# Batch norm on node partitions ahead of the second pass, and eight PSUM banks for the relation table

**Trace summary.** How to read it: one execution, slowest core, us unless ns; L and a number is a source line. 1 busy time by engine, 2 the same in 40 slices (tenths; PEclk the granted TensorE clock), 3 DMA queues, 4 the chain that set the end, 5 groups by cost and what they waited for, 6 DMA issues and landing times.

```text
span 4226.4 us, 87995 instructions
## 1 busy us (share of the span) xinstructions
PE 3697.7 (87%) x22310; PEld 2247.8 (53%) x22310; DVE 3652.1 (86%) x10286; ACT 3129.5 (74%) x7705; POOL 2952.5 (70%) x2940
## 2 busy tenths in 40 slices
PE   7999999999995767777777699999999988888887
PEld 5777777777773333333333255555555544444444
DVE  8999999999998999999999777777777768888886
ACT  7999999999994988888888444444444457777776
POOL 6666666666663777777777477777777757777775
PEclk9999999999997999999899799999999999999999
DMA  3222222222221222222222211111111111111111
GB/s 70 45 45 45 45 45 45 45 45 45 45 50 25 41 41 41 40 40 41 41 39 41 52 19 17 18 17 17 18 17 17 17 31 23 23 22 23 23 23 15
DMA packets 221436, 142.85 MB, mean 34 GB/s; under 512 B 74632, under 2 KB 220622, under 8 KB 221262
## 3 DMA queue, kind: packets, MB, share of 16 engines
q0 software_dynamic: 93824, 38.28, 11.7%
q1 hardware_dynamic: 92096, 77.15, 6.9%
q10 hardware_dynamic: 35470, 26.95, 2.2%
HBM read 109.98 MB, written 32.15 MB: 34 GB/s over the span
## 4 chain that ended last, share of the span: by engine, by line
PE 54%; POOL 21%; DVE 11%; issue 9%; DMA 4%; DVEq 0%; ACT 0%; SPq 0%; POOLq 0%; ACTq 0%
PE PS L430 36%; POOL rows L383 21%; PE PS L457 6%; DMA rows<-row_d,ysb 4%; PE PS L574 3%; PE PS L637 3%; DVE prod L1011 2%; PE PS L446 2%; PE PS L435 2%; DVE stk L995 2%; PE PS L587 1%; DVE low L981 1%; DVE sh L1174 1%; DVE prod L1195 1%; DVE msg L1199 1%
## 5 line engine op out<-in xcount | busy, mean ns | idle before, releaser
L430 PE MATMUL PS<-low,stk 128*128 128x392 bf16 (+1 forms) x12120 | 2256.4, 340 | 336.7 <-DVE stk L995 334.9
L430 PEld LDWEIGHTS PS<-low,stk 128*128 128x128 bf16 (+1 forms) x12120 | 1295.5, 114 | 1149.4 <-DVE stk L995 453.2
L383 POOL DMA_INDIRECT rows<-y_d,cidx_i x1316 | 1313.9, 998 | 532.5 <-issue 390.8
L383 POOL DMA_INDIRECT rows<-in_x,ysb x808 | 848.4, 1050 | 407.0 <-DVE prod L1011 215.3
L383 POOL DMA_INDIRECT rows<-row_d,ysb x808 | 787.2, 974 | 311.2 <-issue 218.5
L995 DVE TENSOR_TENSOR stk<-high,part 128x512 bf16<-128x512 bf16 (+1 forms) x1818 | 682.2, 412 | 8.5
L1011 DVE TENSOR_TENSOR prod<-PS,rows 128x640 f32<-128x640 f32 x808 | 626.9, 817 | 19.4 <-PE PS L457 0.4
L702 ACT ACTIVATE ldist<-k,s_lo 128x392 bf16<-128x392 f16 x808 | 436.0, 610 | 30.7 <-DVE ysb L946 22.2
L981 DVE TENSOR_SCALAR low<-k,d_lo 128x784 bf16<-128x784 f16 x808 | 293.6, 425 | 171.0 <-PE PS L430 171.0
L733 ACT ACTIVATE part<-rest 128x116 bf16<-128x116 f32 (+2 forms) x606 | 169.0, 279 | 365.5 <-DVE rest L969 363.7
L730 ACT ACTIVATE part<-msg 128x116 bf16<-128x116 f32 (+2 forms) x606 | 172.5, 285 | 358.4 <-DVE msg L1199 193.2
(11 more groups left out here) (183 smaller groups left out, 5025.8 us busy)
## 6 DMA issues: line engine op xcount, KB each, us to landing
hid_d<-hids ACTq DMA_DIRECT2D x404, 64.0 KB
hids<-hid_d SPq DMA_DIRECT2D x202, 128.0 KB
attr<-in_attr SPq DMA_DIRECT2D x202, 112.0 KB
rows<-y_d,cidx_i POOLq DMA_INDIRECT x1316, 2.4
rows<-in_x,ysb POOLq DMA_INDIRECT x808
rows<-row_d,ysb POOLq DMA_INDIRECT x808
hi_r<-srow_d SPq DMA_DIRECT2D x75, 128.0 KB, 3.2
key_r<-srow_d SPq DMA_DIRECT2D x50, 112.0 KB, 3.0
```

The lines of the kernel that those rows point to most:

```text
L383: eng.indirect_dma_start(rows[r][:, u * (width + room) + room:(u + 1) * (width + room)], None, table, bass.IndirectOffsetOnAxis(idx[:, g * ...
L430: last = mm(PS[0:cols, ACC + half, 0:LO8], stk[b][:, part_, u * cols:(u + 1) * cols], low[b][:, u, half * LO8:(half + 1) * LO8], start=Fal ...
```

**Timings so far.**

| what | before |
|---|---|
| time, median of 3 runs | 4227.85 us (4225.84 to 4229.95) |
| the profiled execution's own time, its span | 4228.24 us, 4226.4 us |
| granted TensorE clock, mean | 0.964 |
| TensorE matmuls busy | 3697.7 us (87%) |
| VectorE busy | 3652.1 us (86%) |
| ScalarE busy | 3129.5 us (74%) |
| GpSimd busy | 2952.5 us (70%) |
| chain that ended last | PE 54%, POOL 21%, DVE 11%, issue 9%, DMA 4% |

**Reference program.**

```python
def _seg_mean(x, idx, n):
    s = jax.ops.segment_sum(x, idx, num_segments=n)
    c = jax.ops.segment_sum(jnp.ones((idx.shape[0],), x.dtype), idx, num_segments=n)
    return s / jnp.maximum(c, 1.0)[:, None]
...
out = _seg_mean(msg, src, N)                    # first pass: N x (16 + 4 * 3)
s0 = _bn_scalar(out[:, :NS], bn0_gs, bn0_bs)    # (x - mean) / sqrt(var + EPS) * g + b
v0 = out[:, NS:].reshape(N, NV, 3)
vn = jnp.sqrt((v0 ** 2).mean(axis=(0, 2)) + EPS)
v0 = v0 / vn[None, :, None] * bn0_gv[None, :, None]
...
s = s0[dst]                                     # second pass gathers the normed rows
v = v0[dst]
...
x_src = x[src]                                  # relational net, layer 1
for r in range(W.shape[0]):
    mask = (edge_type == r).astype(x.dtype)
    s = jax.ops.segment_sum(x_src * mask[:, None], dst, num_segments=x.shape[0])
    cnt = jax.ops.segment_sum(mask, dst, num_segments=x.shape[0])
    out = out + (s / jnp.clip(cnt, 1.0)[:, None]) @ W[r]
```

**Patch.** Between the passes, the sums are transposed first: eight transposes bring the 116 x 784 block to 98 partitions by node, in two PSUM banks. Counts, means, norm and scaling then run on 98 partitions with 32 nodes x 28 channels along the free axis, in r2 itself. The sums over nodes are a reduction along the free axis and one matmul with a matrix of ones. The copies of the target counts into r2, and the reciprocal source counts for the second pass (widened and transposed), go to ScalarE. The relation table's sets of four matmuls alternate between banks 4 to 7 and 0 to 3; the root matmuls, which use two of those banks, wait for all the copies.

```diff
-            for half in range(2):
-                last = mm(PS[0:M1, HP + half, 0:LO8], k(Q_CNT, M1, M1), acc[0:M1, half * LO8:(half + 1) * LO8],
-                          start=True, stop=True)
+            for c in range(C4):
+                last = nc.tensor.transpose(NODES_T[:, c * P:c * P + M1], acc[0:M1, c * CH:(c + 1) * CH], k(Q_ID, M1, M1))
+            done(last)
+            eng.wait_ge(s_node, 5)
+            for c in range(C16):
+                last = nc.tensor.transpose(PS[0:CH, HP + 1, c * P:(c + 1) * P], cdt[:, c * CH:(c + 1) * CH], k(Q_ID, P))
             done(last)
             eng.wait_ge(s_node, NODE_SUM1)
-            done(mm(PS[0:M1, 5, 0:1], k(Q_SUM, M1, M1), st[0:M1, 0:1], start=True, stop=True))
+            done(mm(PS[0:CH, 6, 0:FN], k(Q_ONE, CH, CH), nst[:, 0:FN], start=True, stop=True))
             eng.wait_ge(s_node, NODE_SQ1)
-            done(mm(PS[0:M1, 6, 0:1], k(Q_SQ, M1, M1), st[0:M1, 2:3], start=True, stop=True))
+            done(mm(PS[0:CH, 7, 0:FN], k(Q_ONE, CH, CH), nst[:, 0:FN], start=True, stop=True))
+            eng.wait_ge(s_wide, 1)
+            for c in range(C8):
+                last = nc.tensor.transpose(PS[:, HP, c * CH:(c + 1) * CH], cnt_wide[:, c].rearrange("p h f -> p (h f)"),
+                                           k(Q_ID, CH, CH))
             done(last)
...
             for n in range(4 * C8):
-                if n >= 4:
-                    eng.wait_ge(s_yact if n % 2 else s_ysb, n // 2 - 1)
+                if n >= 8:
+                    eng.wait_ge(s_yact if n % 2 else s_ysb, n // 2 - 3)
                 q = n % 4
-                done(mm(PS[0:CH, 4 + q, :], x1t[q * HID:(q + 1) * HID, (n // 4) * CH:(n // 4 + 1) * CH],
+                done(mm(PS[0:CH, pair_of(n), :], x1t[q * HID:(q + 1) * HID, (n // 4) * CH:(n // 4 + 1) * CH],
...
+            eng.wait_ge(s_ysb, Y1_EACH)
+            eng.wait_ge(s_yact, Y1_EACH)
...
-            root(M1, NODE_VAR1)
+
+            r2c = r2[:, :, FT - NREL:FT].rearrange("p (h c) f -> p c h f", h=16)
+            eng.wait_ge(s_pe, 2)
+            for c in range(C16):
+                last = act(r2c[:, c], PS[0:CH, HP + 1, c * P:(c + 1) * P].rearrange("p (h f) -> p h f", h=16), ACT.Copy)
+            last.then_inc(s_cnt, 1)
+            eng.wait_ge(s_node, NODE_COUNTS)
+            act(cnt_wide, cnt[:, :].rearrange("p (h c) -> p c h", h=8).unsqueeze(3).broadcast_to([CH, C8, 8, NS]), ACT.Copy)\
+                .then_inc(s_wide, 1)
+            eng.wait_ge(s_node, NODE_VAR1)
+            act(nst[:, 0:NS + NV], nst[:, 0:NS + NV], ACT.Sqrt).then_inc(s_act, 1)
 
             act(shf, shf, ACT.Copy, scale=3.0 ** -0.5).then_inc(s_rt, 1)
 
+            eng.wait_ge(s_pe, 5)
+            act(rec[:, 0:LO8], PS[:, HP, 0:LO8], ACT.Copy).then_inc(s_recd, 1)
+            eng.wait_ge(s_cnt, 1)
             eng.wait_ge(s_node, NODE_ROWS1)
             eng.dma_start(row_d.rearrange("(q p) f -> p q f", p=CH), r2[:, :, :]).then_inc(s_tab, 16)
...
             link(v.tensor_copy(acc[0:M1, :].rearrange("p (a n) -> p a n", a=2), PS[0:M1, ACC:ACC + 2, 0:LO8]))
+            link(v.tensor_scalar(cdt[:, :].rearrange("p (a n) -> p a n", a=2), COUNTS, 1.0, None, ALU.max))
+            link(v.reciprocal(cdt[:, :], cdt[:, :]))
...
             eng.wait_ge(s_pe, 1)
-            link(v.tensor_scalar(rec[0:M1, :].rearrange("p (a n) -> p a n", a=2), PS[0:M1, HP:HP + 2, 0:LO8], 1.0, None,
-                                 ALU.max))
-            link(v.reciprocal(rec[0:M1, :], rec[0:M1, :]))
-            link(v.scalar_tensor_tensor(acc[0:M1, :], acc[0:M1, :], NS ** -0.5, rec[0:M1, :], ALU.mult, ALU.mult))
...
+            link(v.tensor_scalar(by_c, nt[:, :, :, F1 - 1], 1.0, None, ALU.max))
+            link(v.reciprocal(cnt[:, :], cnt[:, :]))
+            at("counts", NODE_COUNTS)
+            link(v.tensor_scalar(lnm[:, :], cnt[:, :], NS ** -0.5, None, ALU.mult))
+            link(v.tensor_tensor(r2[:, :, 0:FN].rearrange("p (h c) f -> p c h f", h=4), nt[:, :, :, 0:FN],
+                                 lnm[:, :].rearrange("p (h c) -> p c h", h=4).unsqueeze(3).broadcast_to([CH, C4, 4, FN]),
+                                 ALU.mult))
+            clear_last(FN)
+            link(v.tensor_reduce(nst[:, 0:FN], r2[:, :, 0:FN].rearrange("p q f -> p f q"), AX, ALU.add))
+            at("sum", NODE_SUM1)
+            eng.wait_ge(s_pe, 3)
+            link(v.tensor_scalar(nst[:, FN:FN + NS], PS[0:CH, 6, 0:NS], 1.0 / NODES, None, ALU.mult))
+            link(v.tensor_tensor(x0, x0, nst[:, FN:FN + NS].unsqueeze(1).broadcast_to(wide), ALU.subtract))
+            clear_last(NS)
+            link(v.tensor_tensor(squares.rearrange("p f q -> p q f"), r2[:, :, 0:FN], r2[:, :, 0:FN], ALU.mult))
+            link(v.tensor_reduce(nst[:, 0:FN], squares, AX, ALU.add))
+            at("sq", NODE_SQ1)
+            eng.wait_ge(s_pe, 4)
+            link(v.tensor_reduce(nst[:, NS:NS + NV], PS[0:CH, 7, NS:FN].rearrange("p (j c) -> p j c", c=3), AX, ALU.add))
+            link(v.tensor_scalar(nst[:, 0:NS], PS[0:CH, 7, 0:NS], 1.0 / NODES, EPS, ALU.mult, ALU.add))
+            link(v.tensor_scalar(nst[:, NS:NS + NV], nst[:, NS:NS + NV], 1.0 / (3 * NODES), EPS, ALU.mult, ALU.add))
+            at("var", NODE_VAR1)
+            eng.wait_ge(s_act, 1)
+            link(v.reciprocal(nst[:, 0:NS + NV], nst[:, 0:NS + NV]))
+            link(v.tensor_tensor(nst[:, 0:NS + NV], nst[:, 0:NS + NV], bn0_s[:, 0:NS + NV], ALU.mult))
+            link(v.tensor_tensor(x0, x0, nst[:, 0:NS].unsqueeze(1).broadcast_to(wide), ALU.mult))
+            link(v.tensor_tensor(xv0, xv0, nst[:, NS:NS + NV].unsqueeze(1).unsqueeze(3).broadcast_to([CH, NQ, NV, 3]), ALU.mult))
+            link(v.tensor_tensor(x0, x0, bn0_s[:, NS + NV:2 * NS + NV].unsqueeze(1).broadcast_to(wide), ALU.add))
+            at("rows1", NODE_ROWS1)
...
-            eng.wait_ge(s_pe, 5)
-            r2v = r2[:, :, 0:FT - NREL].rearrange("p (h c) f -> p c h f", h=4)
-            for c in range(C4):
-                link(v.tensor_copy(r2v[:, c], PS[0:CH, c // 4, (c % 4) * M1:(c % 4 + 1) * M1]
-                                   .rearrange("p (h f) -> p h f", h=4)[:, :, 0:F1 - 1]))
-            r2c = r2[:, :, FT - NREL:FT].rearrange("p (h c) f -> p c h f", h=16)
-            for c in range(C16):
-                link(v.tensor_copy(r2c[:, c], PS[0:CH, 2, c * P:(c + 1) * P].rearrange("p (h f) -> p h f", h=16)))
-
-            link(v.tensor_copy(rec[:, 0:LO8], PS[:, 7, 0:LO8]))
-            at("rows1", NODE_ROWS1)
             later_arrays()
```

More of the change, by code:

```diff
@@ L46 @@
 K_IOTA, K_H29, K_H32, K_H16, K_END = 0, LO4, LO4 + M1, LO4 + M1 + P, LO4 + M1 + 2 * P
-Q_ID, Q_CNT, Q_SUM, Q_SQ, Q_B0, Q_B1, Q_S16 = 0, P, P + M1, P + 2 * M1, P + 3 * M1, 2 * P + 3 * M1, 3 * P + 3 * M1
-Q_PAD4 = 4 * P + 3 * M1
-Q_ISS, Q_PAD8, Q_KEY4, Q_HI4 = Q_PAD4 + 1, Q_PAD4 + 2, Q_PAD4 + 3, Q_PAD4 + 3 + LO4 // KEYS
+Q_ID, Q_ONE, Q_S16 = 0, P, 2 * P
+Q_PAD4, Q_PAD8, Q_KEY4, Q_HI4 = 3 * P, 3 * P + 1, 3 * P + 2, 3 * P + 2 + LO4 // KEYS
 Q_KEY8, Q_HI8 = Q_HI4 + 1, Q_HI4 + 1 + C8
@@ L82, in gnn_kernel @@
         w2a_s, w2b_s = sb("w2a_s", [H1AT + HROWS, NW1]), sb("w2b_s", [H1AT + HROWS, NW1])
-        bn0_s, bn1_s = sb("bn0_s", [M1, 2]), sb("bn1_s", [P, 2])
+        bn0_s, bn1_s = sb("bn0_s", [CH, 2 * NS + NV]), sb("bn1_s", [P, 2])
         rb1_s, rb2_s = sb("rb1_s", [P, 1]), sb("rb2_s", [P, 1])
@@ L142, in gnn_kernel @@
         r2 = sb("r2", [CH, NQ, FT])
+        FN = NS + 3 * NV
+        cnt, nst = sb("cnt", [CH, NQ]), sb("nst", [CH, FN + NS])
+        squares = prod[0:CH, :, :].rearrange("p a n -> p (a n)")[:, 0:FN * NQ].rearrange("p (f q) -> p f q", q=NQ)
+        cnt_wide = sq[0:CH, 0:C8 * P].rearrange("p (c h f) -> p c h f", c=C8, h=8)
+        pair_of = lambda n: 4 * (1 - n // 4 % 2) + n % 4
         xr = sb("xr", [CH, C8, 8 * NS])
@@ L162, in gnn_kernel @@
         ACC, HP, WP = 0, 2, 4
+        NODES_T = PS[0:CH, WP:WP + 2, :].rearrange("p a n -> p (a n)")
         COUNTS = PS[:, ACC:ACC + 2, LO8:LO8 + LO16 // 2]
@@ L185, in gnn_kernel @@
         s_at = sem("target_block_onehots")
+        s_cnt, s_wide, s_recd = sem("target_counts_placed"), sem("source_counts_wide"), sem("source_counts_placed")
         s_vec, s_dwin = sem("vectors_loaded"), sem("target_windows_made")
@@ L491, in _ @@
             eng.wait_ge(s_node, 3)
-            for half in range(2):
-                last = mm(PS[0:M1, HP + half, 0:LO8], k(Q_CNT, M1, M1), acc[0:M1, half * LO8:(half + 1) * LO8],
-                          start=True, stop=True)
+            for c in range(C4):
[4 more added lines that the diff above has]
+                last = nc.tensor.transpose(PS[0:CH, HP + 1, c * P:(c + 1) * P], cdt[:, c * CH:(c + 1) * CH], k(Q_ID, P))
             done(last)
             eng.wait_ge(s_node, NODE_SUM1)
-            done(mm(PS[0:M1, 5, 0:1], k(Q_SUM, M1, M1), st[0:M1, 0:1], start=True, stop=True))
+            done(mm(PS[0:CH, 6, 0:FN], k(Q_ONE, CH, CH), nst[:, 0:FN], start=True, stop=True))
```

(53 more changed lines are left out.)

**Predicted.** The serial VectorE chain between the passes was taken to lie on the path that sets the end. Its 10 us and the relation table's 2.8 us together make 12.8 us less: 4215 us, range 4209 to 4221 us.

**Effect.** New time over old: 0.9957, so close to no change.

The changed kernel takes 4210.64 us (median of 6 runs, 4208.48 to 4211.55) against 4228.18 us for the kernel before in the same comparison: 17.5 us less, ratio 0.9957 with a 95% interval of 0.9945 to 0.9970. In a later comparison it took 4210.70 against 4226.73 us, 16.0 us less. The profiled execution of after took 4208.48 us, its span is 4206.7 us (before: 4226.4).

The account below looks back on a forecast made before the run.

Parts of the forecast that it names:

- The norm's chain: Between the passes, copy of the sums to store issue: about 15 us instead of 25.1 us, 10 us less.
- priced by their columns: Wide VectorE operations between the passes: 1.05 ns a column plus 0.15 us, an estimated 1.1 us at 896 columns.
- ScalarE's copies ahead of the store: End of the chain between the passes: these copies bring it from about 14.5 us to 15 us.
- strided reads at half rate: Reads of r2 in the new norm between the passes: at half rate they would only eat some 6 us.
- The store and gather behind it: After the chain between the passes: the 22.1 us wait for store and gather moves forward with the chain.
- The table: Relation table: two sets of banks let matmuls run under copies, 2 to 4 us less on the path, 2.8 taken.
- three rounds of 2.0 instead of 2.8 us: Relation table: a set costs about 2.0 us instead of 2.8 us, over three rounds, giving 2 to 4 us.
- a second pass that starts in a worse phase: Second pass: 0.1 us more for each of 202 groups, 20 us in all, ending at 4235 us; chance of slower 0.03.

**Why the prediction was right, and where it was off.**

The forecast was 4215 us with a range of 4209 to 4221 us; 4210.64 us lies in it, near its lower end. Its direction and its mechanism held: the stage between the passes is a serial chain on the path, and the relation table follows the copies of its banks. Its sum of 12.8 us came from two terms that were off in opposite directions, and it lacked a third. The two terms as measured, 13.7 us, would have ended near 4214.5 us; that the time also stayed in the range with a gain that was not foreseen is due to the range's width.

- **The norm's chain: 10 us less was forecast, 9.3 us was measured** (25.06 us before, 15.74 after). All operations were priced by their columns, 1.1 us at 896 columns. Of the four that are this wide, two took 1.09 us; the two that walk across the rows did not: the first sum, which reads r2 with a step of 36 elements, took 1.72 us, and the squares, which are written turned with a step of 32 elements, took 1.68 us. That is 1.2 us more than priced, partly made up by 0.5 us that was set aside for ScalarE's copies ahead of the store and was not needed: the store is issued 0.09 us after VectorE's last product. It is also far less than the 6 us that the forecast named for strided reads at half rate. The Trainium skill, "SBUF — State Buffer", section "Door 1: The DMA port swizzle", says that consecutive accesses within a 16-byte line run at full rate and those that go to a new line each time pay; the trace agrees in direction, with 1.72 and 1.68 us against 1.09 us.
- **The store and gather behind it moved forward as a whole, as forecast**: 22.08 us before, 22.01 us after. With one more reciprocal of 5.05 us put into the changed chain, the stage grew by 5.3 us and the gain over the kernel before fell to 12.5 us from 16.0 to 17.5 us.
- **The table: 2.8 us forecast, 4.4 us measured.** The step that failed was to take 2.06 us, the time from the start of a set of matmuls to its copies, as what a set costs when sets follow each other. It is a latency: the 16 matmuls took 6.21 us together, and the copies of a set 1.23 us, and from the second set on these pace it. (From its own figures, three rounds of 2.0 instead of 2.8 us, the forecast would have had 2.4 us; 2.8 was a choice within 2 to 4.) The stretch to the first picked rows fell from 14.13 to 9.75 us. With this part of the change alone the kernel took 4226.87 against 4230.95 us, 4.1 us less, with an interval of the ratio that just reaches 1 (0.9981 to 1.0001).
- **The third pass: nothing was forecast, about 3 to 5 us was gained.** The forecast treated the rest of the kernel as shifted but unchanged, and the one effect on another pass that it named was a second pass that starts in a worse phase and loses 20 us. The second pass showed no such change: 1029.0 to 1034.9 us in all profiles, whichever norm. But the new norm is six VectorE instructions shorter, and so the third pass's loop lies elsewhere in VectorE's stream. Once a turn VectorE's selection of the relation starts about 0.11 us instead of 0.22 us after the matmuls that it waits for, TensorE's pause shrinks by as much, and 23 turns last 903 to 905 us instead of 909 to 911. When six one-element memsets put the loop back in its old place, the step was 0.22 us again, the turns 909.2 us, and the kernel took 4216.12 against 4228.63 us, 12.5 us less: close to the forecast's 12.8 us. So 3.5 to 5.0 us of the gain went, 0.5 us of them in the table's stretch. In the kernel before, too, the step is 0.11 us in the two turns that are written out outside the loop. The same step did not move with the places of the SBUF tiles or with the length of ScalarE's stream.

So the main cause of the measured gain is the shorter chain between the passes, 9.3 us of the 16.0 to 17.5; the table gives 4.1 to 4.4 us, and most of the rest, 2.3 to 4.1 us, is the third pass's shorter turn, an effect of the position of code and not of what the change computes.

**What to carry to other kernels.**

A serial stage between two pipelined passes was worth about its full length here, so price it; count its wide operations by columns per partition, and prefer a layout in which per-node factors are a few columns rather than hundreds. Price an operation that walks across rows apart from one that reads along them. Where a gain exceeds the stages that were changed, compare the untouched loops turn by turn before crediting the change: a few instructions more or less ahead of a loop can change a wait in it, and a build padded with as many idle instructions tells.

**What the runs showed of the hardware.**

The same loop of the same instructions had two speeds, by where it lay in VectorE's stream. The step from the end of four matmuls to the instruction that waits for them was about 0.11 us in all 25 turns of the changed kernel. In the kernel before it was about 0.22 us in 22 of the loop's 23 turns and 0.46 us in the loop's first, but 0.11 us in the two turns that are written out ahead of the loop and behind it. Six one-element instructions ahead of the loop turned the fast loop into the slow one. The Trainium skill, "Runtime: NRT & Kernel Launch", section "Instruction fetch mechanics", says that an engine's instructions are fetched in blocks of 256 and that a taken branch to a block outside those held stalls. A fetch in every turn is not what the traces here show: between 2487 and 3340 us, some 21 turns, the instruction queues of the kernel before moved 6 packets, and those of the changed kernel 6 between 2473 and 3320 us. What makes the slow place slow stays open.

The turns of the third pass also come in two lengths, about 38.7 and 40.1 us (38.6 and 40.0 with the shorter step), mostly in alternation. In the long ones TensorE's granted clock falls for some 3.4 us, from 2.4 to 1.2 GHz, 0.2 to 1.3 us after the pause of 2.1 us (2.0 with the shorter step) has ended. Stretches of 1 us of the kernel before, from the pause that ended at 2584.64 us on (busy time of PE, PEld, DVE, ACT and POOL, then the granted clock as a share of 2.4 GHz, DMA share and GB/s):

```profile
2584.00:2585.00 1.00, 0.36 (x3) 0.23 (x4) 1.00 (x4) 0.33 (x1) 0.70 (x2) 1.00 0.16 16
2585.00:2586.00 1.00, 1.00 (x7) 0.54 (x6) 1.00 (x5) 0.00 (x0) 0.70 (x2) 0.81 0.00 0
2586.00:2587.00 1.00, 1.00 (x5) 0.48 (x4) 1.00 (x4) 0.79 (x3) 0.99 (x1) 0.50 0.12 25
2587.00:2588.00 1.00, 1.00 (x5) 0.48 (x4) 0.97 (x4) 1.00 (x5) 0.70 (x1) 0.50 0.49 83
2588.00:2589.00 1.00, 1.00 (x5) 0.48 (x4) 1.00 (x5) 0.42 (x1) 0.69 (x2) 0.50 0.10 26
2589.00:2590.00 1.00, 1.00 (x8) 0.59 (x7) 0.25 (x2) 0.72 (x3) 0.69 (x2) 0.99 0.12 16
```

Of the 23 turns 13 or 14 were long in the five kernels with the 0.22 us step and 12 in all five with the 0.11 us step. So 0.11 us a turn is 2.5 us, and one or two long turns fewer, at 1.4 us each, bring it to 3.9 to 5.3 us, an estimate that takes in the 4.3 us between the medians of the two kinds (909.4 and 905.1 us for the 23 turns). That the shorter pause makes the fewer long turns was not tested by itself.
